# Second-layer bias inside PSUM, tokens turned by TensorE, and two more weight quarters cast ahead of time

### Which function is being tuned?

```python
def _L0_ffn_ref(x, rms_w, gate_w, W1, b1, W2, b2):
    ms = jnp.mean(x * x, axis=-1, keepdims=True)
    xn = x * jax.lax.rsqrt(ms + EPS) * rms_w
    logits = jnp.einsum('btd,ed->bte', xn, gate_w)
    scores = jax.nn.softmax(logits, axis=-1)
    top1_idx = jnp.argmax(scores, axis=-1)
    top1_score = jnp.max(scores, axis=-1)
    out = jnp.zeros_like(xn)
    for e in range(E):                                   # E = 8
        h = jax.nn.silu(jnp.einsum('btd,df->btf', xn, W1[e]) + b1[e])   # 1024 -> 4096
        ye = jnp.einsum('btf,fd->btd', h, W2[e]) + b2[e]                # 4096 -> 1024
        out = jnp.where((top1_idx == e)[..., None], ye, out)
    return out * top1_score[..., None]

xn = _layernorm(x, axis=-1)
x = x + _L0_attn_ref(xn, w_qkv, w_o) + _L0_ffn_ref(xn, rms_w, gate_w, W1, b1, W2, b2)
```

### Which lines change?

The second-layer bias is no longer gathered and added at eviction. A one-hot matrix over experts (24 rows: the float32 bias is split into three bfloat16 parts) times the bias table opens each block's PSUM sum, and the eviction is a copy. The block's tokens come by a plain DMA, TensorE transposes them (eight 128x128 pieces, into a PSUM bank that this stage did not use), and VectorE copies them out. Three quarters of the second layer instead of one have a bfloat16 copy in DRAM: 56 casts instead of 40, of which 52 are spread over the attention from unit 30 on (before: from unit 60) and 4 are started when its last pair begins. Block 0 still gathers its second to fourth second-layer quarters as float32.

```diff
+B2_STEPS = 9
-NCAST = 32 + NE
-CAST_FROM = 60
+NQ2 = 3
+NCAST = (4 + NQ2) * NE
+NCAST7 = 4
+CAST_FROM = 30
+_two = [(4 + q, e) for q in range(NQ2) for e in range(NE)]
+_one = [(q, e) for e in range(NE) for q in range(4)]
+_last = _two[len(_two) - NCAST7:]
+_two = _two[:len(_two) - NCAST7]
+_all = sorted([((i + 0.5) / len(_one), c) for i, c in enumerate(_one)]
+              + [((i + 0.5) / len(_two), c) for i, c in enumerate(_two)])
+CAST_ORDER = [c for _, c in _all] + _last
...
         s0, s1 = u0 + CAST_FROM, u0 + per * (NPAIR - 1) - 30
-        for ci in range(NCAST):
-            self.slots[s0 + ci * (s1 - s0) // NCAST].items.append(("cast", ci))
+        for ci in range(NCAST - NCAST7):
+            self.slots[s0 + ci * (s1 - s0) // (NCAST - NCAST7)].items.append(("cast", ci))
...
+                def cast(ci):
+                    if ci >= 2:
+                        w.wait_ge(s_cast[ci % 2], 16 * (ci // 2))
+                    q, e = CAST_ORDER[ci]
+                    if q < 4:
+                        r = (4 * e + q) * 128
+                        dst, srcw = w1qb[r:r + 128, :], w1q[r:r + 128, :]
+                    else:
+                        r = (4 * e + q - 4) * 128
+                        dst, srcw = w2qb[q - 4][e * 128:(e + 1) * 128, :], w2q[r:r + 128, :]
+                    g_.dma_start(dst, srcw).then_inc(s_cast[ci % 2], 16)
...
+                for ci in range(NCAST - NCAST7, NCAST):
+                    cast(ci)
...
                 def load_xt(b):
-                    if b >= 2:
-                        sy.wait_ge(s_h, 32 * (b - 1))
-                    sy.dma_start_transpose(xsT[b % 2][:].rearrange("p (c t) -> p c t", c=8),
-                                           xsort_sp[128 * b:128 * (b + 1), :]).then_inc(s_xt[b % 2], 16)
+                    if b >= 1:
+                        sy.wait_ge(s_xtp, b)
+                    sy.dma_start(xsr[:], xsort_sp[128 * b:128 * (b + 1), :]).then_inc(s_xt[b % 2], 16)
...
-                    if b >= 2:
-                        g_.wait_ge(s_yev, b - 1)
-                    g_.indirect_dma_start(b2blk[b % 2][:], None, b2_in[:, :],
-                                          IndirectOffsetOnAxis(b2i32[:, b:b + 1], 0)).then_inc(s_gb2[b % 2], 16)
...
-                            if q == 0:
+                            src, last = w2q, last_row
+                            if q < NQ2 and b >= 1:
                                 at = IndirectOffsetOnAxis(w20i[:, b:b + 1], 0)
-                            g_.indirect_dma_start(w2s[q], None, (w2q if q else w2qb)[:, :], at,
-                                                  bounds_check=last_row if q else last_row0,
+                                src, last = w2qb[q], last_row0
+                                if b == 1 and q == NQ2 - 1:
+                                    for i in range(2):
+                                        g_.wait_ge(s_cast[i], 16 * (NCAST // 2))
+                            g_.indirect_dma_start(w2s[q], None, src[:, :], at, bounds_check=last,
                                                   oob_is_err=False).then_inc(s_gw2[q], 16)
...
                     if q == 0:
-                        t.wait_ge(s_xt[b % 2], 16 * (b // 2 + 1))
+                        t.wait_ge(s_xte, b + 1)
...
-                    if q == 0 and b >= 1:
-                        t.wait_ge(s_yev, b)
+                    if q == 0:
+                        if b >= 1:
+                            t.wait_ge(s_yev, b)
+                        t.wait_ge(s_b2, B2_STEPS)
+                        for dn in range(2):
+                            t.matmul(ps_y[:, dn * 512:(dn + 1) * 512], eoh[:, b * 128:(b + 1) * 128],
+                                     b2s[:, dn * 512:(dn + 1) * 512], start=True, stop=False)
...
+                def turn_x(b):
+                    t.wait_ge(s_xt[b % 2], 16 * (b // 2 + 1))
+                    if b >= 2:
+                        t.wait_ge(s_xte, b - 1)
+                    for cd in range(8):
+                        ins = t.transpose(ps_w[b % 2][:].bitcast(BF16)[:, cd * 128:(cd + 1) * 128],
+                                          xsr[:, cd * 128:(cd + 1) * 128], idb[:])
+                    ins.then_inc(s_xtp, 1)
+
+                turn_x(0)
                 for b in range(NB):
                     w1_phase(b, 0)
+                    if b + 1 < NB:
+                        turn_x(b + 1)
                     w1_phase(b, 1)
...
+                def turned_out(b):
+                    v.wait_ge(s_xtp, b + 1)
+                    if b >= 2:
+                        v.wait_ge(s_h, 32 * (b - 1))
+                    v.tensor_copy(xsT[b % 2][:], ps_w[b % 2][:].bitcast(BF16)).then_inc(s_xte, 1)
...
                 for b in range(NB):
+                    if b + 1 < NB:
+                        turned_out(b + 1)
                     v.wait_ge(s_w2d, 4 * (b + 1))
-                    v.wait_ge(s_gb2[b % 2], 16 * (b // 2 + 1))
                     if b >= 2:
                         v.wait_ge(s_yst[b % 2], 16 * (b // 2))
-                    v.tensor_add(ysv[b % 2], b2blk[b % 2][:], ps_y[:]).then_inc(s_yev, 1)
+                    v.tensor_copy(ysv[b % 2], ps_y[:]).then_inc(s_yev, 1)
```

More of the change, by code:

```diff
@@ L239, in _build @@
     gate_t = DT("gate_t", [128, 8 * NE], F32, kind="ExternalInput").ap()
-    b2_in = DT("b2_in", [NE, D], F32, kind="ExternalInput").ap()
+    b2_in = DT("b2_in", [3 * NE, D], F32, kind="ExternalInput").ap()
+    b2c_in = DT("b2c_in", [3 * NE, 4], F32, kind="ExternalInput").ap()
     w1q = DT("w1q", [NE * 4 * 128, 8 * 1024], F32, kind="ExternalInput").ap()
@@ L254, in _build @@
     attnx_sp = DT("attnx_sp", [TOWN, D], F32, kind="Internal").ap()
-    w2qb = DT("w2qb", [NE * 128, 8 * 1024], BF16, kind="Internal").ap()
+    w2qb = [DT(f"w2qb{q}", [NE * 128, 8 * 1024], BF16, kind="Internal").ap() for q in range(NQ2)]
     w1qb = DT("w1qb", [NE * 4 * 128, 8 * 1024], BF16, kind="Internal").ap()
@@ L270, in _build @@
     b1i32 = E(nc.sbuf_tensor("mb1i32", [128, NB], I32))
-    b2i32 = E(nc.sbuf_tensor("mb2i32", [128, NB], I32))
+    ebl = E(nc.sbuf_tensor("mebl", [128, NB], F32))
     sc16 = E(nc.sbuf_tensor("msc16", [128, NCH], F32))
+    idb = E(nc.sbuf_tensor("mid", [128, 128], BF16))
     pool = E(nc.sbuf_tensor("pool", [128, 53504], BF16))
@@ L306, in _build @@
         cap = Ea(nc.sbuf_tensor("acap", [128, 4 * 128], BF16))
-        idb = Ea(nc.sbuf_tensor("aid", [128, 128], BF16))
         rtc = Ea(nc.sbuf_tensor("artc", [128, 256], BF16))
@@ L337, in _build @@
         tb = Ea(nc.sbuf_tensor("atb", [128, NB * NE], F32))
-        ebl = Ea(nc.sbuf_tensor("aebl", [128, NB], F32))
         skip = Ea(nc.sbuf_tensor("askip", [128, NB], F32))
@@ L409, in _ @@
                         elif it[0] == "cast":
-                            ci = it[1]
                             w.wait_ge(s_pv, sl.pv)
[L412 to L420, removed]
+                            cast(it[1])
                 last_row = g_.to_reg(NE * 512 - 1)
@@ L424, in _ @@
                 for i in range(2):
-                    w.wait_ge(s_cast[i], 16 * (NCAST // 2))
+                    w.wait_ge(s_cast[i], 16 * ((NCAST - NCAST7) // 2))
                 w.wait_ge(s_qk, u7)
@@ L434, in _ @@
                                           bounds_check=last_row, oob_is_err=False).then_inc(s_gw1[q], 16)
-                g_.indirect_dma_start(W2S[0], None, w2qb[:, :], IndirectOffsetOnAxis(w20i[:, 0:1], 0),
+                g_.indirect_dma_start(W2S[0], None, w2qb[0][:, :], IndirectOffsetOnAxis(w20i[:, 0:1], 0),
                                       bounds_check=g_.to_reg(NE * 128 - 1), oob_is_err=False).then_inc(s_gw2[0], 16)
@@ L826, in gate_tail @@
                     step(v.tensor_copy(b1i32[:], bif[:]))
-                    step(v.tensor_copy(b2i32[:], ebl[:]))
                     yield
@@ L879, in _build @@
     s_gb1 = [sem(f"s_gbias1_{i}") for i in range(2)]
-    s_gb2 = [sem(f"s_gbias2_{i}") for i in range(2)]
+    s_b2l = sem("s_b2_loaded")
+    s_b2 = sem("s_b2_parts")
     s_h = sem("s_h_mm")
+    s_xtp = sem("s_x_turned")
+    s_xte = sem("s_x_turned_out")
     s_silu = sem("s_silu")
@@ L899, in _build @@
         b1blk = [Em(nc.sbuf_tensor(f"mb1{i}", [128, 32], F32)) for i in range(2)]
-        b2blk = [Em(nc.sbuf_tensor(f"mb2{i}", [128, D], F32)) for i in range(2)]
+        b2s = Em(nc.sbuf_tensor("mb2s", [3 * NE, D], BF16))
+        b2c = Em(nc.sbuf_tensor("mb2c", [3 * NE, 4], F32))
+        eoh = Em(nc.sbuf_tensor("meoh", [3 * NE, NB * 128], BF16))
+        xsr = Em(nc.sbuf_tensor("mxr", [128, D], BF16))
         xsT = [Em(nc.sbuf_tensor(f"mxt{i}", [128, 8 * 128], BF16)) for i in range(2)]
@@ L919, in load_xt @@
                 def load_xt(b):
-                    if b >= 2:
-                        sy.wait_ge(s_h, 32 * (b - 1))
-                    sy.dma_start_transpose(xsT[b % 2][:].rearrange("p (c t) -> p c t", c=8),
```

(41 more changed lines are left out.)

### What did one profiled run look like?

How to read it: one execution, slowest core, us unless ns; L and a number is a source line. 1 busy time by engine, 2 the same in 40 slices (tenths; PEclk the granted TensorE clock), 3 DMA queues, 4 the chain that set the end, 5 groups by cost and what they waited for, 6 DMA issues and landing times. The chain is left out here.

```text
span 2691.1 us, 65910 instructions; the slowest of 8 cores (2604.6 to 2691.1 us)
## 1 busy us (share of the span) xinstructions
PE 2162.1 (80%) x26099; PEld 1455.8 (54%) x26306; DVE 672.0 (25%) x1741; ACT 1464.1 (54%) x1989; POOL 282.9 (11%) x315
## 2 busy tenths in 40 slices
PE   2768877788888887998898887796967787786997
PEld 2555644555555554665565554464645554554663
DVE  3446513444443322323224221100000000000006
ACT  3445776666666765787787789832322322322330
POOL 0000000000000110000000000032222222222311
PEclk9889988999999988999999999899988998988999
DMA  6545598888787898989898834159599985959329
GB/s 164 161 147 173 143 164 147 200 193 199 180 181 168 161 218 154 198 170 158 180 177 173 180 117 128 25 124 246 170 184 256 257 228 116 246 131 225 82 67 330
DMA packets 107559, 465.51 MB, mean 173 GB/s; under 512 B 49808, under 2 KB 50560, under 8 KB 82048
## 3 DMA queue, kind: packets, MB, share of 16 engines
q0 software_dynamic: 38624, 251.59, 47.2%
q1 hardware_dynamic: 68640, 209.70, 26.3%
HBM read 892.16 MB, written 135.53 MB: 382 GB/s over the span
## 5 line engine op out<-in xcount | busy, mean ns | idle before, releaser
L633 ACT ACTIVATE apt<-pss 128x1024 bf16<-128x1024 f32 (+1 forms) x1120 | 1097.7, 1008 | 420.1 <-PE pss L510 376.0
L1048 ACT ACTIVATE mhs<-mph,mb 128x128 bf16<-128x128 f32 x736 | 253.7, 367 | 604.4 <-PE mph L997 574.7
L997 PE MATMUL mph<-mxt,pool 128*128 128x128 bf16 x5888 | 357.6, 221 | 49.1 <-ACT mhs L1048 25.8
L997 PEld LDWEIGHTS mph<-mxt,pool 128*128 128x128 bf16 x5888 | 341.8, 99 | 76.5 <-issue 61.9
L563 PE MATMUL psj<-pool 128*128 128x128 bf16 x4096 | 324.5, 230 | 65.5 <-ACT pool L654 22.9
L555 PE MATMUL psj<-pool 128*128 128x512 bf16 x891 | 279.2, 404 | 75.3 <-DMA pool<-xnt_sp 18.2
L563 PEld LDWEIGHTS psj<-pool 128*128 128x128 bf16 x4096 | 251.3, 103 | 151.9 <-issue 151.0
L1010 PE MATMUL mpy<-mw,mhs 128*128 128x512 bf16 x713 | 189.5, 430 | 99.5 <-DMA mw<-w2q,mwi 98.7
L529 PE MATMUL pso<-pool,apt 128*128 128x65 bf16 x4352 | 234.2, 196 | 39.8 <-issue 36.4
L529 PE MATMUL pso<-avp,apt 128*128 128x65 bf16 x4352 | 237.2, 198 | 31.6 <-issue 23.5
L529 PEld LDWEIGHTS pso<-pool,apt 128*128 128x128 bf16 x4352 | 197.5, 99 | 114.9 <-issue 69.0
(11 more groups left out here) (121 smaller groups left out, 1380.8 us busy)
## 6 DMA issues: line engine op xcount, KB each, us to landing
pool<-xnt_sp SPq DMA_DIRECT2D x96, 1024.0 KB, 12.6
w1qb<-w1q POOLq DMA_DIRECT2D x32, 2048.0 KB, 20.8
pool<-x_str SPq DMA_DIRECT2D x96, 512.0 KB, 4.5
xnt_sp<-pool SPq DMA_DIRECT2D x16, 1024.0 KB, 6.3
w2qb<-w2q POOLq DMA_DIRECT2D x8, 2048.0 KB, 20.1
ysort_sp<-pool SPq DMA_DIRECT2D x23, 512.0 KB
out<-pool SPq DMA_DIRECT2D x16, 512.0 KB, 12.5
pool<-wp POOLq DMA_DIRECT2D x8, 768.0 KB, 14.2
```

Of the source, the lines that this page charges most:

```text
L633: s.activation(PT[u % NPT][:].rearrange("p (h q) -> p h q", h=2)[:, :, 0:n], ps_s[u % 2][:].rearrange("p (h q) -> p h q", h=2)[:, :, 0:n], ...
L997: ins = t.matmul(ps_h[nh % 4][:, 0:128], w1s[q][:, dc * 1024 + ffc * 128:dc * 1024 + ffc * 128 + 128], xsT[b % 2][:, dc * 128:(dc + 1) * 128],
L1048: s.activation(hsl[q][:, ffc * 128:(ffc + 1) * 128], ps_h[nh % 4][:, 0:128], AF.Silu, bias=b1blk[b % 2][:, q * 8 + ffc:q * 8 + ffc + 1]).t ...
```

### What were the times without the change?

| | |
|---|---|
| time, median of 3 runs | 2733.45 us (2666.14 to 2763.28) |
| profiled execution, its own time | 2692.89 us |
| its span, slowest core (core 4) | 2691.1 us |
| spans of the 8 cores | 2604.6 to 2691.1 us |
| TensorE busy | 2162.1 us (80%) |
| ScalarE, VectorE, GpSimd busy | 54%, 25%, 11% |
| share of the chain that ended last: DMA of second-layer weights | 12% |
| DMA queue of GpSimd / of SyncE, share of 16 engines | 47.2% / 26.3% |

### Did it help?

Slower: a run takes 4.7% more time than it did.

The kernel became slower: 2807.53 us median (2793.51 to 2852.4, 10 runs) against 2693.48 us for the kernel before (10 runs); the ratio is 1.0468, 95% interval 1.042 to 1.0516. In some executions of a kernel the cores of one die run at a lower granted clock and the time is some per cent longer; ratios and intervals leave these out. The profiled execution took 2807.28 us (span 2805.5 us, core 4 again), 114.4 us more than the 2692.89 us of before.

What follows compares the result with a forecast made beforehand. Expert stage bound by TensorE while an expert's weights stay, by the DMA queue when they change. Terms -97 - 10 + 22 + 3 + 5 = -77 us, from 2692.89 us to about 2615 us; range 2550 to 2690 us.

Steps and rivals of the forecast that it cites:

- the expert stage: Expert stage: changes of expert wait for DMA; two of three slow quarters made fast save 14 us a change, 97 us in seven.
- fewer small transfers: Expert stage: dropping the transposing loads and bias gathers frees the DMA queue a little more, put at 10 us saved.
- the bias preparation: Start of the expert stage: preparing the bias costs some 3 us more.
- the new work of TensorE: Expert stage: eight transposes and two bias matmuls a block add 0.53 + 0.44 us, 22 us in 23 blocks.
- the twelve casts in attention for 5 us: Attention: 12 more casts ask for 151 us of 211 us free, fit tightly, and are charged 5 us.
- The strongest counter-case: Attention: DMA is full, casts delay rereads over 1 us for each of 96 groups, 100 us; ends near 2715 us; no own chance.

### Why was the prediction wrong?

The main cause of the outcome: the 16 added casts of expert weights from float32 to bfloat16 copies in DRAM. In attention the DMA engines had no spare time that could be had for nothing. Twelve of the casts fall before the end of its seventh head pair (of eight), and they put that point off from 1599 to 1795 us; the stage as a whole became 210 us longer, while the expert stage became 100 us shorter. With the bias in PSUM and the turned tokens kept but 40 casts as before, the seventh pair ended at 1605 us again and the time was 0.9996 of the kernel before (0.9956 to 1.0037).

**Right: the expert stage.** The forecast took the slow float32 quarters as what a change of expert waits for, and two of them turned into bfloat16 as worth 14 us a change, 97 us in seven. A change of expert now costs 10 us instead of 25. Between 40 and 56 casts, with the rest of the change kept, the stage shrank from 860.4 to 766.9 us on the slowest cores and from 851.4 to 765.8 us by the medians of the eight. The sum for the whole stage was -82 us (quarters, fewer small transfers, the new TensorE work and the bias preparation); measured were -100 us on the slowest core and -84.5 us by the medians.

**Nearly right: the new work of TensorE.** It was put at 0.53 us of transposes and 0.44 us of bias matmuls a block, 22 us in all, and the loads and gathers dropped at a gain of 10 us. The two bias matmuls take 0.53 us in the chain and a block's transposes 0.45 us, yet a block without a change of expert takes 29.68 us instead of 29.99. The waits of the first layer's matmuls for ScalarE fell from 25.8 to 5.7 us in the stage, and the stage's granted clock rose from 0.92 to 0.96; that these two make room for the new work is argued, not shown. With 40 casts, bias and turned tokens the stage's median is 851.4 us against 850.3 before, so the two parts together are worth nothing either way. A cost not forecast stands at the stage's start: the second block's tokens, held back until the single buffer is read, land with two float32 weight gathers in flight. They stand for 17.4 us in the chain that ended last, of which TensorE idles 11.1 us.

**Wrong: the twelve casts in attention for 5 us.** The prediction said that they ask for 151 us of the DMA engines (12.6 us each), that 211 us stand free, and that they fit; so it charged 5 us. This is the step that failed: about 200 us were paid, 196 us up to the end of the seventh pair and 210 us in the whole stage. Two things are wrong in it.

First, the price of a cast. 12.6 us was read off a gather into on-chip memory in the expert stage. A cast from DRAM to DRAM among attention's loads takes the 16 engines 15.9 us with 40 casts in the stage and 17.0 us with 52. From 250 us to the end of the seventh pair, GpSimd's queue (q0) and SyncE's (q1) took these shares of the engines (last column), first before, then after:

```profile
q0 software_dynamic: 5344, 92.80, 46.6%
q1 hardware_dynamic: 26704, 136.26, 34.8%
```

```profile
q0 software_dynamic: 6304, 117.97, 59.5%
q1 hardware_dynamic: 26497, 135.54, 30.7%
```

For GpSimd's queue that is 629 us of all engines before (46.6% of 1349 us) and 919 us after (59.5% of 1545 us): 290 us more, not the 151 forecast. The casts that were there before became dearer too.

Second, the idle share is not free. All queues together left 240 us idle before (17.8% of 1349 us) and 141 us after (9.1% of 1545 us): of the supposed 211 us only 99 were used up, and the stretch grew by 196 us to hold the rest of the work. (This is bookkeeping of one stretch; the runs with other numbers of casts are the evidence.) Without casts the seventh pair ended at 1446 us, with 24 at 1483 (1.5 us per cast), with 40 at 1605 (7.7 us per cast), with 52 at 1795 (15.8 us per cast). So the slack was used up well before: with 24 casts TensorE was busy for 98% of the time from 1000 to 1400 us at a DMA share of 0.60, while the kernel before, at shares of 0.78 to 0.89, had it busy for 81% to 88%. The likely reason is that a share of 0.85 averages stretches in which the engines are full and loads wait with others in which little is asked of them, and that the three token buffers do not carry the loads over the full ones; no run here varied the buffers. What is shown is the delay itself: the reread of a token group landed after 4.9 us without casts, 7.5 with 24, 13.0 with 40 and about 20 with 52.

The rereads are on SyncE's queue, the casts on GpSimd's, and still the former's landing time grew fourfold with the latter's number. The Trainium skill says in "DMA: Bandwidth & Descriptors", section "Issuing engines are not separate DMA queues", that transfers started by different engines run on the same 16 DMA engines and interleave. The trace agrees with that, as the landing times of 4.9 to about 20 us show.

**The strongest counter-case was the one that came, too cheap.** It had the DMA engines full in fact, and the casts delay 96 rereads by 1 us each, 100 us. TensorE's waits for the rereads did rise by 88 us (18.2 to 106.0). The rest of the 196 us was not in it: 77 us of other idling, among them 31 us at the router's transposes on the slowest core and 25 us ahead of the products with the values, for which the profile names no cause; and 31 us in which TensorE was busy longer for the same work. Its mean granted clock from 1000 to 1500 us was 0.96 before, with TensorE busy for 88% of the time, and 0.88 after, with 76%; with 24 casts, from 1000 to 1400 us, it was 1.00, the full clock, with 98%.

The earlier start of the casts, a rival for the loss, fell: with 52 casts started from unit 60 on, as in the kernel before, the seventh pair ended at 1800 us and the kernel took 2821.82 us.

### What carries over to other kernels?

Moving transfers into a stage where the DMA engines seem to have spare time is to be priced from the same kind of transfer in that stage (its landing time and its queue's share there), and against what each one brings: here a cast brought 5 to 6 us later, and cost 1.5 us as one of the first 24 but 15.8 us as one of the last 12. By these prices even some of the 40 casts of the kernel before cost more than they bring: with 24 (three first-layer quarters of each expert, bias and turned tokens kept) the one execution took 2656.12 us, less than each of the 13 executions of the kernel before that were timed beside it (2665.93 to 2736.39 us), though one execution is not enough to call it faster. Whether a stage still has slack is shown by landing times and by what a load's reader waits for, sooner than by a mean busy share; a run with the transfers taken out shows it directly. A change that bundles a part that pays with a part that does not is to be split before it is judged.

### What did the runs show of the hardware that was not expected?

The engine time of one cast, 2 MB written from 4 MB read, grew with the number beside it: 13.5 us with 24 casts in the stage, 15.9 with 40, 17.0 with 52. What the DMA engines' share leaves free then overstates the room, since the same bytes take more of their time as more are asked for.

The stage slowed long before the share reached one: between 24 and 40 casts, at a mean share of 0.64 to 0.84 in attention, 16 casts added 122 us.

The flow stopped growing there as well. From 250 us to the end of the seventh pair, the slowest core wrote 123 GB/s without casts, 160 with 24, 170 with 40 and 166 with 52, and its other seven cores are within 5 GB/s of that: the last twelve casts raised the share of busy time, not the bytes per second.
